# Another spread of spare TensorE products around the gated mix of a four-layer decoder on one core

### What does this kernel compute?

```python
logits = h1 @ mlp2_w.T + mlp2_b
p = jax.nn.softmax(logits / temp, -1)
p = jnp.maximum(p, PROB_FLOOR)
p = p / jnp.sum(p, -1, keepdims=True)
o = p[..., 0:1] * local_short + p[..., 1:2] * local_long + p[..., 2:3] * delta_out + p[..., 3:4] * v_direct
o = o + jax.nn.sigmoid(conv_res_logit)[None, None, :, None] * local_short
o = _rmsnorm(o, norm_w)
o = o.reshape(b, l, H * DV) @ o_w.T
```

### Which lines change?

Of the spare products (numbers for one sequence), thirteen in place of nine stand behind the turned logits; the four behind each half of the mix go, and five stand behind the second half.

```diff
-            spare_products(4, 9)
+            spare_products(4, 13)
             for half in range(2):
                 pe.wait_ge(S["mix_ready"], half + 1)
...
                 last.then_inc(S["o_ps"], 1)
-                spare_products(4, 4)
+            spare_products(4, 5)
```

### What does the profiler show before the change?

The page is one execution under the profiler, slowest core; times in us unless marked ns, Lnnn a source line. Parts: engine busy times, 40 slices in busy tenths (PEclk is TensorE's granted clock), DMA queues, the critical chain, the costliest instruction groups (busy, mean ns, idle before and its releaser), DMA issues. The chain is left out here.

```text
span 2439.6 us, 36690 instructions
## 1 busy us (share of the span) xinstructions
PE 1972.1 (81%) x13072; PEld 1442.7 (59%) x13072; DVE 1732.4 (71%) x5838; ACT 573.5 (24%) x1027; POOL 417.8 (17%) x336
## 2 busy tenths in 40 slices
PE   5789891899898927998989459989894497699996
PEld 3676441776783416856944248569441384488885
DVE  2787799988675999986768999867579982212221
ACT  2343231022242310122424100324321001122221
POOL 2043000001550000005500000054000000334443
PEclk9689995898899967988999769999997598799998
DMA  8301011022010201131001010410010100178886
GB/s 196 67 1 21 14 48 69 2 70 50 20 22 0 57 5 71 33 72 36 9 13 44 18 70 2 104 35 1 9 35 26 70 2 35 53 209 211 219 215 147
DMA packets 158663, 145.26 MB, mean 60 GB/s; under 512 B 102510, under 2 KB 133842, under 8 KB 156386
## 3 DMA queue, kind: packets, MB, share of 16 engines
q1 hardware_dynamic: 114658, 74.11, 11.8%
q10 hardware_dynamic: 26752, 49.89, 6.5%
q0 software_dynamic: 17088, 19.10, 4.5%
HBM read 120.71 MB, written 24.46 MB: 60 GB/s over the span
## 5 line engine op out<-in xcount | busy, mean ns | idle before, releaser
L2051 POOL DMA_INDIRECT rows_d<-xn,slot_u x48 | 47.5, 990 | 1537.8 <-DVE slot_u L2017 1524.3
L1695 PE MATMUL bank<-arena 128*128 128x256 f32 x1024 | 250.3, 394 | 0.0
L1669 PE MATMUL bank<-xT,arena 128*128 128x512 f32 x512 | 225.7, 594 | 2.3 <-ACT arena L643 2.3
L1710 PE MATMUL bank<-arena 128*128 128x32 f16 x4096 | 157.3, 192 | 68.5 <-DVE arena L1585 68.5
L1695 PEld LDWEIGHTS bank<-arena 128*128 128x128 f32 x1024 | 192.5, 195 | 22.9
L1710 PEld LDWEIGHTS bank<-arena 128*128 128x128 f16 x4096 | 152.6, 117 | 86.9 <-DVE arena L1585 62.7
L2202 DVE TENSOR_SCALAR arena<-bank,arena 128x256 f32<-128x256 f32 x76 | 37.8, 540 | 217.3 <-PE bank L2144 217.3
L873 DVE SCALAR_TENSOR_TENSOR arena<-arena,long_w 128x512 f32<-128x512 f32 x248 | 175.6, 769 | 0.2
L1413 POOL TENSOR_TENSOR arena<-arena,level_mask 128x512 f32<-128x512 f32 x96 | 137.8, 1440 | 218.8 <-SPq L2275 118.7
L1669 PEld LDWEIGHTS bank<-xT,arena 128*128 128x128 f32 x512 | 97.0, 190 | 121.2 <-issue 113.4
L1678 PE MATMUL bank<-ident,arena 128*128 128x128 f32 x48 | 12.3, 429 | 185.8 <-DVE arena L1553 106.4
(11 more groups left out here) (364 smaller groups left out, 3835.6 us busy)
## 6 DMA issues: line engine op xcount, KB each, us to landing
arena<-in_W ACTq DMA_DIRECT2D x76, 512.0 KB, 4.2
arena<-in_fir_long SPq DMA_DIRECT2D x8, 2048.0 KB, 11.7
arena<-in_downT SPq DMA_DIRECT2D x64, 256.0 KB, 2.7
arena<-in_up SPq DMA_DIRECT2D x16, 1024.0 KB, 8.2
arena<-rows_d ACTq DMA_DIRECT2D x38, 256.0 KB, 3.6
arena<-in_W SPq DMA_DIRECT2D x8, 1024.0 KB, 8.6
rows_d<-arena SPq DMA_DIRECT2D x15, 256.0 KB, 4.5
arena<-in_wq SPq DMA_DIRECT2D x1, 2048.0 KB, 9.4
```

What stands on the lines that cost most here:

```text
L1669: last = nc.tensor.matmul(B[n % 2][:, :], tab_d[:, (n // 2) % 2, n % 2, k, :], xT[:, k, :], start=(k == 0), stop=(k == KD - 1))
L1695: last = nc.tensor.matmul(B[6 + t % 2][:, 0:D], grid[:, j, t * P:(t + 1) * P], tab_u[:, j, :], start=(j == 0), stop=(j == XC - 1))
L1710: last = nc.tensor.matmul(B[n % 4][:, t * YC:(t + 1) * YC], hx[:, t // SIDE, :, t % SIDE], hw[:, i, t // SIDE, :, t % SIDE], start=(i == 0 ...
```

### What were the times without the change?

| what | value |
|---|---|
| time, median of 3 runs | 2440.54 us (2439.87 to 2440.87) |
| the profiled execution, its time | 2441.46 us |
| its span | 2439.6 us |
| mean granted TensorE clock | 0.88 |
| PE busy | 1972.1 us, 81% of the span, 13072 matmuls |
| DVE busy | 1732.4 us, 71% |
| ACT busy | 573.5 us, 24% |
| POOL busy | 417.8 us, 17% |
| spare products (L947) | 168 matmuls, median 593 ns each |

### Faster or slower?

New time over old: 0.9936, so faster.

The kernel with the change takes 2426.01 us (median of four runs, 2423.93 to 2428.47) against 2440.70 us before, over the runs made beside it. The ratio is 0.9936 with a 95% interval from 0.9924 to 0.9948: 0.64% faster, 14.7 us by the medians.

The account below looks back on a forecast made before the run. The chain through VectorE's mix and norm was the bound, TensorE only where its queue held the next step back. Of 13.7 us from that wait, 5 us if the clock fell, most was expected: 12.5 us, so 2428 us, between 2420 and 2436.

Parts of the forecast that it names:

- the queue's term: Second mixed half's turn, queued behind four spare products: without them some 3.4 us of each sequence go, 13.7 us over four.
- The added products have room: Behind the logits thirteen products end near 259.4, a microsecond before the first half's turn; the fifth fits 1.51 us idle before L637.
- The thirteen are worth nothing directly: First mixed half: four more products should lift its clock, but VectorE sets the second half's start, so no direct gain.
- The clock under the second half: Idle of about 1.7 us ahead of the second half: a clock fall doubles turn and product (2.00 us), returning about 2.3 us.
- the forecast named this without a size: Ahead of L637: a shorter idle may speed up what follows; no size given.
- The way to slower: Half clock through second half and five spare products (8.9 us) holds L637 back 3.8 us: 2451 us; slower chance 0.06.

### Why was the prediction right?

The forecast was 2428 us, 12.5 us under the time before; the kernel took 2426.01 us, 14.5 us under the 2440.54 us that the forecast started from. The change was run and traced a second time (2425.02 us); that is the repeated trace below. The main cause is the one forecast: four spare products stood in TensorE's queue between the first mixed half's output product and the second half's turn, and since the queue is worked through in order, they held the second half back by 3.75 us in the first sequence of the trace before (ready at 265.17, turned at 268.92). With the change it is ready at 265.31 and turned at 265.36. Over all four sequences the wait was 16.9 us before and 0.2 us after. With those four products alone taken away the kernel took 2425.64 us, as long as with the whole change. That the total came within 2 us of the forecast is in part luck, as two terms that were not in the sum nearly cancelled (below).

**The size of the queue's term.** Forecast: 3.4 us a sequence, 13.7 us in all, read from the first sequence, which had the shortest wait of the four. The stage from the turned logits to the turn of the normalised blocks fell by 15.3 us with the change, 1.4 us less than the wait that went, because the second half's turn took 1.03 to 1.06 us in place of 0.60 in three sequences. With those four products alone gone it fell by 13.9 us. The step held, and its size was a little low.

**The added products have room.** Forecast: thirteen end a microsecond ahead of the first half's turn, and the fifth fits into the idle at the end. In the first sequence of the first trace after, 1.15 us and 0.64 us of idle are left. Where the clock fell under the second half it was tighter: in the second sequence of the repeated trace the five products took 5.68 us and the next turn followed them with no idle at all.

**The thirteen are worth nothing directly.** Forecast: four more products lift the first half's clock, but VectorE sets when the second half starts. The lift was only partial: with thirteen the first half's turn took 0.66 us in place of 1.12, and its product, in the first trace, 1.99 us in one sequence and 2.93 to 2.99 us in three, in place of 3.4 to 3.8 us. And they were worth a little: with nine, and none behind the first half, the first half's product at the half clock held the second half back by 0.30 to 0.64 us a sequence, 2.2 us in all. In the time this cannot be seen: without the four behind the first half, nine and thirteen gave 2425.64 and 2424.07 us. Where the four stay, thirteen in place of nine alone gave 2429.93 us. There the stage fell by 4.4 us only; the larger part of that gain lies outside it: in its trace the similarity products (the first matmuls on the normalised blocks) ran at the full clock, worth 6.6 us, which was not foreseen.

**The clock under the second half.** Forecast: should it fall, 2.3 us a sequence come back (four times the 1.1 us then left is 4.4 us, not 5). It fell under the second half's turn and product in two of four sequences of the repeated trace, and in them the stage took 28.6 us, against 26.0 us where both ran at the full clock, in the first sequence of the first trace: 2.6 us. The price was about right. In the first trace none of the four fell so far; in three of them, and in the two others of the repeated trace, the turn alone ran below the full clock (0.93 to 1.07 us) and the stage took 26.2 to 26.4 us.

**What the sum left out.** Two terms of the first trace were not in the sum. The similarity products ran at the full clock, so that the way from the turn of the normalised blocks to the search fell by 6.6 us over four sequences; the forecast named this without a size. And all that follows became 7.7 us longer, most of it as half clock in the mixture's gate in two sequences, some 3 us each. The second is not shown to be a cost of the change: in the repeated trace of the same kernel all that follows took 2038.7 us, in the first 2047.4 us, and before the change 2039.7 us. The 14.0 us between the two spans of the first traces are thus the 15.3 us up to the turn of the normalised blocks and these 6.6 us, less 7.7 us, and less 0.1 us by which the first sequence came to the stage later (with rounding). In the repeated trace the three terms are 10.6, 6.7 and a gain of 1.0 us, 18.3 us together against 14.2 us in the first. Both lie over the 12.5 us forecast, and the first is near it only because the last two terms nearly cancel there.

**The way to slower.** Forecast as the strongest: the clock stays at half through the second half and the five products, which then take 8.9 us and hold the next turn back. The longest seen is 5.68 us, in the repeated trace, because the clock came back while they ran (0.55 from 768.2 to 770.9 us, 1.00 from there), so little of that price was paid.

What stays open is what the fifth product is worth. With it the similarity products ran at the full clock in all twelve sequences of three traces. With four at the end they met the half clock in ten of twelve sequences, but in none of four where thirteen products and the four behind the first half stand too, so the fifth is not all that decides it. And with five in place of four the time is not shorter, 2426.01 and 2425.02 against 2424.07 us, with single runs between 2420 and 2428 us; the later clock moves by as much as it would give.

### What carries over to other kernels?

Work that is put into an in-order queue to keep an engine's clock up must stand where the next real step is surely not ready yet; look for a real step that starts with no idle time straight behind filler, and compare its start with the end of the step that feeds it. Half clock on a piece whose successor waits for another engine costs only what it outlasts that engine by, here 0.3 to 0.6 us a sequence, so the filler that cures it there buys little. When part of a gain seems to be given back in stages that the change does not touch, trace the same kernel twice before explaining it.

### What did the runs show of the hardware?

The granted clock of one and the same piece of work changes between executions of the same kernel: four matmuls of L1908 in the mixture took 3.78 us in one trace and 1.98 us in the next, and four sequences of the stage around the change took 105.0 and 109.7 us in these two traces. The Trainium skill ("TensorE: Matmul & The Clock Gate", section "What's actually happening") says of a kernel's start that the number of matmuls that run cold, at the lower clock, varies from run to run for the same kernel. These two traces show the like far behind the start.

Far from an edit the time moves as well: the rest of the kernel, which no edit touched, took between 2036.0 and 2047.4 us in seven traces, a scatter of 11.4 us beside a gain of 14.7 us, and 8.7 us of it lie between two traces of one kernel. In a single pair of traces a difference of that size in untouched stages shows nothing about the edit.
